# Adding a tile's edge sums in 13 small operations instead of five, in a two-layer graph network

**Trace summary.** How to read it: one execution, slowest core, us unless ns; L and a number is a source line. 1 busy time by engine, 2 the same in 40 slices (tenths; PEclk the granted TensorE clock), 3 DMA queues, 4 the chain that set the end, 5 groups by cost and what they waited for, 6 DMA issues and landing times.

```text
span 899.8 us, 19743 instructions
## 1 busy us (share of the span) xinstructions
PE 814.1 (90%) x5447; PEld 609.8 (68%) x5447; DVE 530.0 (59%) x2141; ACT 473.8 (53%) x1903; POOL 428.1 (48%) x433
## 2 busy tenths in 40 slices
PE   5676699999989989978888878999999999999997
PEld 4226488889978989877777868887555556555554
DVE  7979789899979989877677768866000004000002
ACT  1101799899979989977777767872100102000001
POOL 2677777777777777777777777400000000000000
PEclk9755699999989999997989898999999999999999
DMA  7797878776656566656466556457888886888862
GB/s 256 237 311 246 255 193 244 219 201 193 197 152 177 171 182 204 179 171 187 130 173 182 179 141 190 149 190 292 291 302 315 303 298 229 310 298 302 311 246 73
DMA packets 160353, 199.73 MB, mean 222 GB/s; under 512 B 118287, under 2 KB 127422, under 8 KB 153843
## 3 DMA queue, kind: packets, MB, share of 16 engines
q1 hardware_dynamic: 128600, 135.60, 48.1%
q10 hardware_dynamic: 18298, 48.52, 14.8%
q0 software_dynamic: 13344, 14.54, 5.4%
HBM read 118.83 MB, written 78.75 MB: 220 GB/s over the span
## 4 chain that ended last, share of the span: by engine, by line
PE 35%; POOL 33%; issue 16%; DMA 10%; SPq 2%; DVE 2%; POOLq 0%; ACT 0%; DVEq 0%; ACTq 0%
POOL records L534 33%; PE acc L996 29%; DMA records<-stage 6%; DMA stage<-metaX 4%; PE acc L882 1%; PE acc L900 1%; SPq L370 1%; PE acc L939 1%; DVE z_sb L1415 1%; SPq L417 1%; PE acc L884 1%; PE acc L944 1%; PE acc L816 0%; PE acc L817 0%; SPq L374 0%
## 5 line engine op out<-in xcount | busy, mean ns | idle before, releaser
L534 POOL DMA_INDIRECT records<-stage x416 | 422.4, 1015 | 145.9 <-issue 122.0
L939 PE MATMUL acc<-ohw,ohd 128*128 128x128 f32 (+1 forms) x1300 | 274.2, 293 | 0.0
L708 ACT ACTIVATE arena<-acc 128x256 f32<-128x256 f32 (+1 forms) x625 | 239.4, 383 | 50.5 <-PE acc L944 31.5
L996 PE MATMUL acc<-arena,ohd 128*128 128x447 f32 (+1 forms) x700 | 263.0, 537 | 0.0
L1261 DVE TENSOR_SCALAR ohd<-iotaD,rec 128x128 f32<-128x128 f32 x650 | 203.3, 313 | 78.4 <-PE acc L944 37.9
L944 PE MATMUL acc<-rec,ohs 128*128 128x66 f32 x1300 | 227.0, 257 | 0.0
L996 PEld LDWEIGHTS acc<-arena,ohd 128*128 128x128 f32 x700 | 132.4, 189 | 129.3 <-issue 129.2
L939 PEld LDWEIGHTS acc<-ohw,ohd 128*128 128x128 f32 x1300 | 205.7, 198 | 0.0
L944 PEld LDWEIGHTS acc<-rec,ohs 128*128 128x128 f32 x1300 | 204.6, 198 | 0.3
L660 ACT ACTIVATE ohw<-ohs,rec 128x128 f32<-128x128 f32 x450 | 182.6, 406 | 27.6 <-DVE ohs L1262 27.4
L1262 DVE TENSOR_SCALAR ohs<-iotaF,rec 128x128 f32<-128x128 f32 x650 | 195.2, 300 | 0.1
(11 more groups left out here) (181 smaller groups left out, 450.4 us busy)
## 6 DMA issues: line engine op xcount, KB each, us to landing
arena<-wmat SPq DMA_DIRECT2D x50, 1562.5 KB, 7.7
wmat<-arena ACTq DMA_DIRECT2D x72, 390.5 KB
rec<-records SPq DMA_DIRECT2D x25, 680.0 KB
records<-rec SPq DMA_DIRECT2D x16, 884.0 KB, 4.9
stage<-in_edge_attr_dram SPq DMA_DIRECT2D x103, 128.0 KB
wmat<-arena ACTq DMA_DIRECT2D x24, 391.0 KB
records<-stage POOLq DMA_INDIRECT x416
rec<-records SPq DMA_DIRECT2D x25, 204.0 KB
```

The source lines that it names most:

```text
L534: pool.indirect_dma_start(out=records[:, :], out_offset=bass.IndirectOffsetOnAxis(ap=stage[0:n, k, c, REC:ROW].bitcast(I32), axis=0), in_= ...
L708: act.activation(rows[:, par, :, at:at + n], work[j % 2][:, 0:2 * P].rearrange("p (m n) -> p m n", m=2)[:, :, 0:n], ACT.Copy)
L939: pe.matmul(b[:, P:P + n], ohd[:, s, :], ohw[:, s, P - n:P], start=True, stop=(j < TC - 1), skip_group_check=True)
L996: mm = pe.matmul(acc[:, to:to + n], hslot[:, k, :], wslot[:, k, at:at + n], start=first, stop=False, skip_group_check=True)
```

**Starting point.**

- time, median of 3 runs: 902.82 us (902.64 to 906.44)
- profiled execution: its time / its span: 902.25 us / 899.8 us
- TensorE busy: 814.1 us (90%)
- VectorE (DVE) busy: 530.0 us (59%), 2141 instructions
- ScalarE (ACT) busy: 473.8 us (53%)
- GpSimd (POOL) busy: 428.1 us (48%), 433 instructions
- the adds of edge sums, L1299: 125 of 330 columns, 61.3 us, 493 ns each
- mean granted TensorE clock: 0.933 of full speed

**Reference program.**

```python
edge_index = jnp.stack([src, dst])          # row = src, col = dst in both layers
h = jnp.maximum(_layernorm(x, axis=-1), 0.0)
# layer 0: sum over the edges of a source node of (lin(h)[dst] + edge_attr @ W_edge + b_edge)
msg = (h @ W_lin + b_lin)[col] + (edge_attr @ W_edge + b_edge)
x = x + relu(segment_sum(msg, row, N))
...
# layer 1: two normalised convolutions with weights w (self-loops of weight 1 added)
deg = segment_sum(w, row, n);  dinv = where(deg > 0, rsqrt(deg), 0)
msg = (dinv[row] * w * dinv[col])[:, None] * (h @ W)[col]
h = segment_sum(msg, row, n) + b            # done with W1, b1, relu, then W2, b2
```

**Change tried.** The list of the units ahead of which VectorE adds a slice is longer. The slices are cut from the 25 source tiles by the length of the list: five of five source tiles (330 columns) before, one of one and twelve of two source tiles (66 and 132 columns) after. The first slice is added at j = 2 in place of 4, the last, which signals `edge_added`, at j = 23 in place of 20. The same adds are done after the last tile, one after the other.

```diff
         LOADS = ((0, 6), (6, TC))
-        EDGE_ADDS = (4, 8, 12, 16, 20)
+        EDGE_ADDS = (2, 4, 5, 7, 8, 10, 12, 14, 15, 17, 19, 21, 23)
         FROM = 3
```

**Effect.** Run time went down by 1.1%.

The changed kernel takes 893.08 us (891.58 to 895.00, 4 runs) against 903.8 us (902.64 to 906.44, 4 runs) beside it: a ratio of 0.9888, 95% interval 0.9860 to 0.9915. It is 10.7 us faster; no change, 903.0 us and at least 900.5 us, was forecast.

A forecast was written before the change was run, and what follows sets the result against it. The prediction took GpSimd's scatters and the transfers around them to bound the kernel up to about 577 us, with nearly none of the adds' extra time on the path: 902.8 + 0.3, about 903.0 us, range 900.5 to 906.0 us.

The forecast's parts named there:

- Up to about 577 us the end is set by GpSimd's scatters and the transfers around them, not by the engine that does the adds: The stretch up to about 577 us: scatters are 33% of the chain; VectorE waited 29.1 us for records from 300 us.
- The first half: Up to about 577 us: GpSimd's scatters, 33% of the chain, and the transfers around them set the end.
- The second: Up to about 577 us: the engine doing the adds, VectorE, does not set the end.
- nearly none of what the adds cost lies on the path: In the 25 tiles: of 15 us more for VectorE nearly none counts, as TensorE is fuller early and records are late afterwards.
- the sum: Whole kernel: 902.8 + 0.3, about 903 us.
- What the adds cost VectorE: Adds in the tiles: 0.21 us for 132 columns, 0.6 us more for each tile, 15 us over 25 tiles.
- After the last tile: Thirteen adds standing alone after the last tile end about 0.5 us later, near 602.3 us: 0 to 0.5 us more.
- The way to the other side: Scatters slowed by VectorE's busy share: 0.9% of 460 us, 4 us, so 907 us; chance of over 0.5% slower 0.12.

**Why the prediction was wrong.**

**The main cause.** The kernel is 10.7 us faster (903.8 to 893.1 us) because GpSimd's scatters are held up less by VectorE's adds. An add reads two tensors from SBUF, the engines' on-chip memory. A scatter, an indirect DMA that GpSimd issues, takes 0.96 us by itself; where an add of 330 columns runs 0.15 us after the scatter's start, the scatter nearly always (44 of 46 times) lasts until the add is done and 0.83 us more, up to 1.47 us. Before, 46 of 352 scatters met an add in this way and lost 15.0 us; with adds of 132 and 66 columns 53 met one and lost 6.6 us. The scatters stand in one chain, 0.30 us apart, and the rest of the kernel starts from its end: the stretch of these scatters shrank by 9.3 us, from 463.9 to 454.5. What follows the last scatter stayed at 324 to 328 us in all eight kernels. The two profiled executions differ by only 6.8 us in span, since in the one of after these scatters began 1.7 us later, by a wait for staged edges that varies from 0 to 3 us, and what follows them took 0.8 us more. The 1.4 us between 9.3 and the 10.7 of the medians aren't laid to anything; the runs of one kernel lie 3 to 4 us apart.

**Shown by experiment.** With each add replaced, at its old place, by a reduction of the same 330 columns, which reads one tensor and takes VectorE for the same 0.41 us, the kernel took 889.3 us (ratio 0.985) and no scatter was held by it noticeably (0.014 us each). So neither the time that the adds take from VectorE nor the unevenness of five long ones costs anything worth having; what costs is that the add keeps the scatter out. The reduction also writes less, 5 columns for 330, but the long write isn't it: beside copies that write 352 columns for 0.55 us and read one tensor from SBUF, eight scatters took 0.95 or 0.96 us. Of these differences the second tensor read from SBUF is left. It isn't the only thing that can hold a scatter: with two one-input comparisons of 330 columns in the place of each add the kernel took 901.0 us (ratio 0.996), and 56 scatters took 10.8 us more. With the adds cut into the same small pieces but one right after the other, the kernel took 902.5 us (1.000), and with a one-hot between the pieces 898.6 us against 904.6 (0.993): small adds help when something else stands between them.

**The step that failed: "Up to about 577 us the end is set by GpSimd's scatters and the transfers around them, not by the engine that does the adds".** The first half was right, and it is why the change matters. The second was the false step, and with it that nearly none of what the adds cost lies on the path. I took being off the path as having no influence on it, so that the sum has no term for what the adds do to the scatters: 15.0 us before and 6.6 us after. They neither waited for a scatter nor released one, but they stretched it while it ran.

**What the adds cost VectorE.** I forecast 0.21 us for 132 columns and 15 us in all; 0.22 us and 13.4 us of busy time were measured. Next to none of that reached the end, as forecast.

**After the last tile.** 0 to 0.5 us were forecast for the thirteen adds in a row; they ended 0.55 us later and TensorE waited 0.27 us for them. Right, and small.

**The way to the other side.** I saw that scatters came each 1.33 us where VectorE was busiest and each 1.27 us elsewhere, and priced it by VectorE's busy share: 4 us slower. The influence was real and the quantity wrong. VectorE's busy time rose by 13.4 us and the scatters became shorter. What counts is how long a single operation, or a run of them without a gap, keeps the scatter out: the mean loss of a scatter that met an add fell from 0.33 to 0.12 us while about as many met one. Had every one been held to its add's end, the loss would have been 15.7 us before and 10.6 us after (added up from the starts and ends in the two timelines), so the shorter length alone is worth about 5 us. About 3 us more came because 22 of the 53 slipped by a short add, which only two of 46 did with the long ones; why they did isn't shown. The durations of single scatters, 0.96 us for most and up to 1.47 for some, were in the trace of before and would have told it; the group's mean of 1015 ns hid them.

The Trainium skill, SBUF — State Buffer, "Who interferes with whom", describes this: VectorE's second read port is GpSimd's only one, and an operation with two SBUF inputs locks it for its whole length against a GpSimd operation that reads SBUF. The traces agree for the scatters that were held, which end 0.83 us after the add does; for the 22 that slipped by a short add they don't show it. They also agree with its exception, that a reduction takes no part in it (0.014 us). The same section says that tensor_tensor, the add's kind, had not been seen to stall a DMA, and infers a reason; here it does, by up to 0.51 us, and the measurement decides.

**Left open.** Why a group of three adds without a gap holds some scatters to the end of the third and lets others in at once wasn't settled, nor why 22 of 53 scatters got by a short add. Nor is it shown which of the scatter's reads is kept out. Why one-input comparisons hold some scatters isn't shown either. Small excesses also stand beside the one-hots, 0.05 us in the mean for the 41 scatters of the kernel before that had two of them running 0.15 us after their start, and up to 0.12; no run took those away.

**What to carry to other kernels.**

Where GpSimd issues indirect DMAs back to back on the critical path, look at the durations of single ones, not at their mean, and at what VectorE runs beside the long ones. VectorE operations with two SBUF inputs there should be short and separated by others, or be of a kind that held nothing here, as the reduction and the copy with one SBUF input did; here that was worth more than the 13.4 us of VectorE's busy time that the shorter adds cost. An engine that is off the chain of waits can still stretch what is on it, so a busy share says nothing about that risk, while the length of single operations does.

**What the runs showed of the hardware.**

- A two-input add with 330 columns held an indirect DMA's issue on GpSimd by up to 0.51 us (0.96 to 1.47 us), if it ran 0.15 us after its start; the excess was the time from 0.13 us after the start to the add's end, within 0.024 us on average over 46 cases.
- Of 53 issues that had an add of 132 or 66 columns running at that moment, 31 were held to its end, by 0.20 us in the mean, and 22 took 0.06 us more at most.
- Adds that follow each other without a gap (starts 0.20 us apart, 0.29 us each) acted as one hold for some of the issues: 0.48 to 0.51 us for three.
- A one-input comparison with a per-partition scalar went through 330 columns in 0.30 us and did hold some scatters up, two in a row by as much as 0.66 us; a one-input reduction of 330 columns took 0.41 us and didn't (0.014 us), and neither did a copy of 352 columns with one SBUF input, 0.55 us, nor a fill of 1,650 columns, 1.43 us (scatters 0.95 to 0.96 us).
